# Straight program in place of loops over batches, pairs and tiles, and a reordered prologue

### What does this kernel compute?

```python
xn = _layernorm(x, axis=-1)
x = x + _L0_attn_ref(xn, Wq, Wk, Wv, Wo, bo, rel_pos_bias) + _L0_ffn_ref(xn, ...)

def _L0_attn_ref(x, Wq, Wk, Wv, Wo, bo, rel_pos_bias):   # B=16, T=512, H=16, dh=64
    q, k, v = ((x @ W).reshape(B, T, H, dh).transpose(0, 2, 1, 3) for W in (Wq, Wk, Wv))
    logits = jnp.einsum('bhqd,bhkd->bhqk', q, k)
    # _pos_bias: rel_pos_bias[:, clip(127 - (i - j), 0, 127)] where j <= i, else 0
    logits = (logits + causal[None, None] + _pos_bias(rel_pos_bias, T)[None]) / dh
    probs = jax.nn.softmax(logits, axis=-1)
    out = jnp.einsum('bhqk,bhkd->bhqd', probs, v)
    return out.transpose(0, 2, 1, 3).reshape(B, T, H * dh) @ Wo + bo

def _layer(x, wqkv, qs, ksc, wo, lg, lb, w1, b1, w2, b2):  # twice, 8 heads of 64
    q, k, v = to_heads(split(shift_token(x) @ wqkv, 3))
    q, k = rotary_xpos(l2norm(q) * qs, l2norm(k) * ksc)
    x = x + local_attention(q, k, v) @ wo                  # windows of 64, looking one back
    h = layernorm(shift_token(x)) * lg + lb
    a, g = split(h @ w1 + b1, 2)
    return x + (a * gelu(g)) @ w2 + b2
```

### What does the change do?

All three helpers emit every slot for every engine with constant numbers, without a loop; the loop over the two layers stays. In the prologue the DMAs of the bias rows go from ScalarE's queue to SP's, between the weight loads; first q, k, values and table products write to banks of their own (`ps_q0`, `ps_k0`, `ps_v0`, `ps_flip`); two of the eight table products stay ahead of the first slot and six go into the first two slots, with their copies on ScalarE; the broadcast of a table's far part goes from VectorE to GpSimd. The wait for `wo` goes from the prologue to its first use.

```diff
@@ -50,15 +50,9 @@
 def pair_slots(eng, slot, extra=0):
-    for p in range(HP):
-        slot(0, p, 0)
-    with eng.Fori(0, B // 2 - 1) as i:
+    for b in range(B):
         for p in range(HP):
-            slot(i * 2 + 1, p, 1)
-        for p in range(HP):
-            slot(i * 2 + 2, p, 0)
...
         s_x = [sem("x_loaded_even"), sem("x_loaded_odd")]
...
         @block.sync
         def _(sp):
+            def weight(n, W):
+                sp.dma_start(raw[:, n * HD:n * HD + HD], W).then_inc(s_w[n], 16)
+
+            def hankel_rows(n):
+                sp.dma_start(hankel[:, 4 * n:4 * n + 4, :],
+                             bass.AP(ext_dram.tensor, 4 * n * EXT, [[1, P], [EXT, 4], [1, 2 * P]])).then_inc(s_hank[n], 16)
+
             sp.dma_start(xb[:, 0], xv[:, 0:TT, :]).then_inc(s_x[0], 16)
-            for n, W in enumerate((Wq, Wk, Wv)):
-                sp.dma_start(raw[:, n * HD:n * HD + HD], W).then_inc(s_w[n], 16)
+            weight(0, Wq)
+            sp.wait_ge(s_ext, 3)
+            sp.dma_start(ext_dram, ext).then_inc(s_extd, 16)
+            weight(1, Wk)
+            sp.wait_ge(s_extd, 16)
+            hankel_rows(0)
+            weight(2, Wv)
+            for n in range(1, 4):
+                hankel_rows(n)
+            sp.dma_start(xb[:, 1], xv[:, TT:2 * TT, :]).then_inc(s_x[1], 16)
             sp.dma_start(wo[:], Wo.rearrange("(c p) n -> p c n", p=P)).then_inc(s_wo, 16)
-            sp.dma_start(xb[:, 1], xv[:, TT:2 * TT, :]).then_inc(s_x[1], 16)
             def turn(b, par):
...
                                  yacc[:, 2 * half:2 * half + 2, :]).then_inc(s_out[half], 16)
-            with sp.Fori(0, B // 2 - 1) as i:
-                turn(i * 2, 0)
-                turn(i * 2 + 1, 1)
-            turn(B - 2, 0)
-            turn(B - 1, 1)
+            for b in range(B):
+                turn(b, b % 2)
...
+            def far(n):
+
+                pool.wait_ge(s_tab, n + 1)
+                two = bias_tab[:, 2 * n:2 * n + 2, :]
+                nc.gpsimd.tensor_copy(two[:, :, 0:T - 2 * P],
+                                      two[:, :, T - 2 * P:T - 2 * P + 1].to_broadcast([P, 2, T - 2 * P])).then_inc(s_far, 1)
+
             scale_of(0)
...
+                far(n)
             keep(0, 0)
...
             def slot(b, p, par):
+                if isinstance(b, int) and b == 0 and p < 2:
+                    for n in range(3 * p + 2, 3 * p + 5):
+                        far(n)
                 before = lagging(b, p, par, 1)
                 if before is not None:
...
             act.dma_start(bo_b[:], bo.partition_broadcast(P)).then_inc(s_bo, 16)
-            act.wait_ge(s_ext, 3)
-            act.dma_start(ext_dram, ext).then_inc(s_extd, 16)
-            act.wait_ge(s_extd, 16)
-            for n in range(4):
-                act.dma_start(hankel[:, 4 * n:4 * n + 4, :],
-                              bass.AP(ext_dram.tensor, 4 * n * EXT, [[1, P], [EXT, 4], [1, 2 * P]])).then_inc(s_hank[n], 16)
             for n, hi in enumerate((wq_hi, wk_hi)):
                 act.wait_ge(s_w[n], 16)
                 nc.scalar.activation(hi[:], raw[:, n * HD:n * HD + HD], ACT.Copy).then_inc(s_whi[n], 1)
+
+            def table_out(n):
...
                 for a in range(2):
                     act.wait_ge(s_PV[a], at(vb, HP, 4 * half + 4 - HP))
-                nc.scalar.activation(v[:, t, half * 512:half * 512 + 512], ps_item[:], ACT.Copy).then_inc(s_Ve, 1)
+                nc.scalar.activation(v[:, t, half * 512:half * 512 + 512], src[:], ACT.Copy).then_inc(s_Ve, 1)
             xT_high(0, 0)
-            high((0, 0, 0), s_q, q_hi, s_qh)
-            high((0, 0, 0), s_k, k_hi, s_kh)
+            high((0, 0, 0), s_q, q_hi, s_qh, ps_q0)
+            high((0, 0, 0), s_k, k_hi, s_kh, ps_k0)
+            for n in range(2):
+                table_out(n)
             for n in range(3):
-                value_out((0, n, 0))
-            for n in range(H // 2):
-                act.wait_ge(s_tabp, n + 1)
-                nc.scalar.activation(bias_tab[:, 2 * n:2 * n + 2, T - 2 * P:T],
-                                     bank[4 + n % 3][:].rearrange("p (h c) -> p h c", h=2), ACT.Copy).then_inc(s_tab, 1)
+                value_out((0, n, 0), ps_v0[n])
             def slot(b, p, par):
...
+                first = isinstance(b, int) and b == 0 and p < 2
+                if first:
+                    table_out(3 * p + 2)
                 fills(1)
                 exps(0, 0)
                 if lead is not None:
                     high(lead, s_q, q_hi, s_qh)
                 exps(0, 1)
                 exps(1, 0)
+                if first:
+                    table_out(3 * p + 3)
+                    table_out(3 * p + 4)
                 fills(3)
                 exps(1, 1)
                 exps(2, 0)
...
             statistics(0, 0)
-            for n, (hi, lo) in enumerate(((wq_hi, wq_lo), (wk_hi, wk_lo))):
-                dve.wait_ge(s_whi[n], 1)
-                nc.vector.tensor_tensor(lo[:], raw[:, n * HD:n * HD + HD], hi[:].bitcast(F32),
-                                        ALU.subtract).then_inc(s_wlo[n], 1)
-                if n == 0:
-                    normalise(0, 0)
+            dve.wait_ge(s_whi[0], 1)
+            nc.vector.tensor_tensor(wq_lo[:], raw[:, 0:HD], wq_hi[:].bitcast(F32), ALU.subtract).then_inc(s_wlo[0], 1)
+            normalise(0, 0)
+            dve.wait_ge(s_whi[1], 1)
+            nc.vector.tensor_tensor(wk_lo[:], raw[:, HD:2 * HD], wk_hi[:].bitcast(F32), ALU.subtract).then_inc(s_wlo[1], 1)
             xT_low(0, 0)
-            low((0, 0, 0), s_qh, q_hi, q_lo, s_ql)
-            low((0, 0, 0), s_kh, k_hi, k_lo, s_kl)
+            low((0, 0, 0), s_qh, q_hi, q_lo, s_ql, ps_q0)
+            low((0, 0, 0), s_kh, k_hi, k_lo, s_kl, ps_k0)
             dve.wait_ge(s_wlo[2], 1)
-            for n in range(H // 2):
-                dve.wait_ge(s_tab, n + 1)
-                two = bias_tab[:, 2 * n:2 * n + 2, :]
-                nc.vector.tensor_copy(two[:, :, 0:T - 2 * P],
-                                      two[:, :, T - 2 * P:T - 2 * P + 1].to_broadcast([P, 2, T - 2 * P])).then_inc(s_far, 1)
-            dve.wait_ge(s_far, H // 2)
             def slot(b, p, par):
                 tail = lagging(b, p, par, LAG)
...
+                        if isinstance(b, int) and b == 0:
+                            dve.wait_ge(s_far, p + 1)
                     gate_dve()
                     nc.vector.tensor_tensor_reduce(
...
+                pe.wait_ge(s_hank[n // 2], 16)
+                pe.wait_ge(s_tab, max(n - 2, 0))
+                nc.tensor.matmul(ps_flip[n % 3][:], flip, hankel[:, 2 * n:2 * n + 2, :].rearrange("p h c -> p (h c)"),
+                                 start=True, stop=True).then_inc(s_tabp, 1)
+
+            def values_of(item, out=ps_item):
                 _, n, par = item
                 half, t = divmod(n, TT)
                 tok, col = slice(t * P, t * P + P), slice(half * 512, half * 512 + 512)
-                product(ps_item[:], (xT_hi[:, par, tok], xT_lo[:, par, tok]),
+                product(out[:], (xT_hi[:, par, tok], xT_lo[:, par, tok]),
                         (wv_hi[:, col], wv_lo[:, col])).then_inc(s_V, 1)
...
-            project((0, 0, 0), wq_hi, wq_lo, s_q)
-            pe.wait_ge(s_ql, 1)
+            project((0, 0, 0), wq_hi, wq_lo, s_q, ps_q0)
             pe.wait_ge(s_wlo[1], 1)
-            project((0, 0, 0), wk_hi, wk_lo, s_k)
+            project((0, 0, 0), wk_hi, wk_lo, s_k, ps_k0)
+            pe.wait_ge(s_flip, 1)
+            for n in range(2):
+                flip_rows(n)
             pe.wait_ge(s_wlo[2], 1)
-            pe.wait_ge(s_kl, 1)
             for n in range(3):
-                pe.wait_ge(s_Ve, n)
-                values_of((0, n, 0))
-            pe.wait_ge(s_flip, 1)
-            for n in range(H // 2):
-                if n % 2 == 0:
-                    pe.wait_ge(s_hank[n // 2], 16)
-                pe.wait_ge(s_tab, max(n - 2, 0))
-                nc.tensor.matmul(bank[4 + n % 3][:], flip, hankel[:, 2 * n:2 * n + 2, :].rearrange("p h c -> p (h c)"),
-                                 start=True, stop=True).then_inc(s_tabp, 1)
-            pe.wait_ge(s_wo, 16)
+                values_of((0, n, 0), ps_v0[n])
             def slot(b, p, par):
                 tail = lagging(b, p, par, LAG)
...
+                    if isinstance(yb, int) and (yb, j) == (0, 0):
+                        pe.wait_ge(s_wo, 16)
                     pe.wait_ge(s_O, at(yb, HP, 2 * g + 2))
...
+                first = isinstance(b, int) and b == 0 and p < 2
+                if isinstance(b, int) and (b, p) == (0, 0):
+                    pe.wait_ge(s_Ve, 3)
                 scores(0)
                 scores(1)
+                if first:
+                    for n in range(3 * p + 2, 3 * p + 5):
+                        flip_rows(n)
                 transposes(0)
                 transposes(1)
                 if lead is not None:
...
```

(45 more changed lines are left out.)

### What did one profiled run look like?

How to read it: one execution, slowest core, us unless ns; L and a number is a source line. 1 busy time by engine, 2 the same in 40 slices (tenths; PEclk the granted TensorE clock), 3 DMA queues, 4 the chain that set the end, 5 groups by cost and what they waited for, 6 DMA issues and landing times. The chain is left out here.

```text
span 2878.8 us, 78477 instructions
## 1 busy us (share of the span) xinstructions
PE 2673.1 (93%) x24208; PEld 2000.9 (70%) x24208; DVE 2149.5 (75%) x5783; ACT 2110.9 (73%) x6207; POOL 1597.9 (56%) x1939
## 2 busy tenths in 40 slices
PE   6999999999999999999959999999787999999786
PEld 3666666666666666666638888887676888888575
DVE  4677676776767667677749999998457999999565
ACT  5777676776767767677739999999345999999642
POOL 2434343433434344344348999997226999999521
PEclk9999999999999999999989999999899999999998
DMA  2000000000000000000031111111111111111112
GB/s 68 5 9 9 10 5 8 7 9 9 5 8 7 9 9 5 8 7 5 5 106 38 36 37 37 37 36 37 42 29 34 38 36 37 37 37 36 45 32 74
DMA packets 128405, 75.57 MB, mean 26 GB/s; under 512 B 80197, under 2 KB 110737, under 8 KB 128145
## 3 DMA queue, kind: packets, MB, share of 16 engines
q1 hardware_dynamic: 125824, 70.22, 9.9%
q10 hardware_dynamic: 2320, 2.20, 0.3%
HBM read 17.58 MB, written 8.41 MB: 9 GB/s over the span
## 5 line engine op out<-in xcount | busy, mean ns | idle before, releaser
L282 POOL TENSOR_SCALAR L<-L,rinv 128x128 f32<-128x128 f32 (+3 forms) x1024 | 522.6, 532 | 765.1 <-DVE rinv L465 765.1
L348 ACT ACTIVATE L<-L,nmax 128x128 f32<-128x128 f32 (+3 forms) x1024 | 564.9, 555 | 13.5 <-DVE nmax L452 4.3
L452 DVE CUSTOM_DVE_ANT_0 L<-bank,bias_tab 128x128 f32<-128x128 f32 (+3 forms) x1024 | 473.3, 485 | 100.6 <-PE bank L568 96.7
L860 ACT ACTIVATE f_L<-bank,f_nmax,f_rn 128x128 f32<-128x128 f32 x1024 | 458.5, 477 | 8.7 <-DVE f_nmax L987 5.2
L837 POOL TENSOR_TENSOR f_rn<-f_ssq,f_mhalf 128x16 f32<-128x16 f32 x128 | 404.4, 3160 | 32.6 <-DVE f_ssq L971 28.2
L819 POOL TENSOR_TENSOR f_qkr<-f_ab 128x256 f32<-128x256 f32 x512 | 401.4, 813 | 12.2 <-DVE f_ab L938 12.2
L589 PE MATMUL bank<-ident,L 128*128 128x128 f32 x2560 | 358.6, 280 | 2.2 <-DVE PT L214 1.0
L938 DVE TENSOR_TENSOR f_ab<-bank,f_tab 128x512 f32<-128x512 f32 x512 | 347.9, 680 | 6.7 <-ACT f_sq L850 6.7
L589 PEld LDWEIGHTS bank<-ident,L 128*128 128x128 f32 x2560 | 294.2, 144 | 45.7 <-DVE PT L214 13.0
L214 DVE COPY PT<-bank 128x512 f32<-128x512 f32 x384 | 264.8, 690 | 59.5 <-PE bank L589 56.8
L607 PE MATMUL bank<-PT,v 128*64 128x512 f32 (+3 forms) x2048 | 303.9, 439 | 0.0
(11 more groups left out here) (145 smaller groups left out, 6438.2 us busy)
## 6 DMA issues: line engine op xcount, KB each, us to landing
f_vm<-f_v SPq DMA_DIRECT2D x224, 128.0 KB, 2.3
f_hs<-xf SPq DMA_DIRECT2D x132, 32.0 KB
f_hs<-xf SPq DMA_DIRECT2D x132, 31.8 KB
xb<-in_L_attn_x SPq DMA_DIRECT2D x16, 256.0 KB, 2.8
out<-yacc SPq DMA_DIRECT2D x32, 128.0 KB, 1.8
f_hs<-xf SPq DMA_DIRECT2D x32, 128.0 KB
out<-f_acc SPq DMA_DIRECT2D x4, 1024.0 KB, 7.5
f_hs<-xf SPq DMA_DIRECT2D x32, 127.0 KB
```

The source lines that it names most:

```text
L282: nc.gpsimd.tensor_scalar(t, t, rinv[:, h % RING, a, i:i + 1], 1.0, ALU.mult, ALU.mult).then_inc(s_N, 1)
L348: nc.scalar.activation(t, t, ACT.Exp, bias=nmax[:, p % RING, a, i:i + 1], scale=-1.0, accum_out=rsum[:, p % RING, a, i:i + 1]).then_inc(s_ ...
L452: nc.vector.tensor_tensor_reduce(out=L[:, p % RING, a, LOFF[i]:LOFF[i] + (i + 1) * P], in0=ps_s[a][i % 2][:, 0:(i + 1) * P], in1=bias_tab[ ...
L860: nc.scalar.activation(L[:, ot % 2, a, k, :], ps_s[a][:, k * P:k * P + P], ACT.Exp, bias=nmax[:, ot % 2, a, k:k + 1], scale=rn[:, ot % 2, ...
```

### What were the times without the change?

| | |
|---|---|
| median of 3 runs | 2877.6 us (2874.29 to 2880.67) |
| profiled execution, its own time | 2880.57 us |
| its span in the profile | 2878.8 us |
| PE busy | 2673.1 us (93%) |
| DVE busy | 2149.5 us (75%) |
| ACT busy | 2110.9 us (73%) |
| POOL busy | 1597.9 us (56%) |
| instructions | 78477 |
| instruction queues q8 and q14 | 2.05 MB and 1.11 MB, 261 packets |

### What was expected?

The prediction took TensorE, busy almost without a break in the causal attention, and its own waits as the bound. Sum: 2877.6 - 13.8 - 1 - 9 - 2 - 1 = 2850.8 us, predicted as 2851 us, range 2838 to 2867 us.

### What happened to the run time?

The kernel now needs 2.4% less time.

The changed kernel takes 2810.47 us (median of 4 runs; 2807.99 to 2812.22) against 2877.6 us: ratio 0.9763, 95% interval 0.9751 to 0.9774, or 67 us less. The forecast was 2851 us in a range of 2838 to 2867 us. Its profiled execution took 2812.22 us, span 2810.4 us.

The account below looks back on a forecast made before the run.

Parts of the forecast that it names:

- The attention's jumps: Attention: straight code removes TensorE's six issue waits at the loop's jumps back, 2.3 us each; all 13.8 us counted as gain.
- Local attention: Two tiles take 16.36 us written out, 16.35 us over a jump, so jumps show no cost; 2 us counted for 26 jumps.
- The gated part: Gated part: 1 us from TensorE's wait at its start, and 1 us for the loops' entries and the gated part.
- TensorE's wait ahead of the stage: Start of the gated part: 6.0 us in two waits, may belong to entering its block and stays; 1 us counted.
- the loops' entries and the stage together: Loops' entries and the gated part: 1 us of gain counted.
- The prologue: Prologue: earlier first weight split, separate banks and moved table products, 9 us of gain in sum.
- an earlier split of the first weight: Prologue: with the bias rows' loads on SP, ScalarE's first weight can be split some 5 us earlier.
- q, k and values in banks of their own: Prologue: q, k and values no longer take turns in one bank, about 3 us of gain.
- moving six table products into the first slots: Prologue to slots 0 and 1: 6.9 us of TensorE work returns where TensorE is nearly full; gains perhaps 1 us.
- The rival of instruction supply: Attention and both layers: new code costs 2.3 us 48 times, adding 110 us, near 2960 us; given little, slower overall 0.05.

### Why the gain was 67 us and not 27

The main cause is that the hardware loops cost 57 us in all, measured by a straight program with the old prologue (2820.64 us against 2877.78 us), where the forecast had counted 18 us for them. The new prologue gives the other 10 us; it was not run together with the old loops. By stages of the trace the loops cost 64.6 us (31.9 + 19.6 + 13.1), of which the kernel before made up 5.8 us outside them; where was not tried.

**The attention's jumps: forecast 13.8 us, measured 31.9 us.** Of all terms this one missed by the most, 18.1 us. The forecast took TensorE's wait at the jumps, 2.3 us in each of six, as the whole price, since it was the one large wait in TensorE's list. The stop was rightly read, but more hangs on it. With the loops put back on TensorE's program alone the attention grew by 24.5 us, 13.6 us of them stops. Behind each stop the granted clock fell to 1.2 GHz for some 3.4 us, and a 512-column matmul took 0.63 in place of 0.40 us; at half speed six such stretches lose 10.2 us (an estimate). In the kernel before the clock was low for 27.3 us in all behind its six jumps, which by the same estimate loses 13.7 us, as much as the stops. That time counts as busy, so no wait row shows it. VectorE's loops alone cost 23.7 us: VectorE stops, then TensorE for want of its copy (13.0 us in six waits), and then the clock falls at four of the six. The two costs overlap, most likely because both engines jump near the same slot. A looped batch without a jump is still 0.4 us longer than a straight one (87.15 against 86.77 us); that this is register work is likely, but no run separates it.

The clock does not fall at every stop. With four batches a turn TensorE stopped 2.4 and 2.7 us at the two jumps of the attention, the clock stayed at 2.4 GHz, and the batches took 89.9 and 90.1 us, against 90.9 to 92.8 us in the kernel before. Why it stayed is open.

That the engines must refill their program at such a jump was not measured directly. The runs show that in local attention the length of the turn decides. With its turn doubled to eight tiles, TensorE stopped 3.2 us at each of 12 jumps and each cost 5 to 6.3 us, where a turn of four tiles had stopped nobody; that kernel took 2923.71 us, slower than the kernel before, with 18 jumps in place of 42. In the attention, where the turn was long already, doubling it left the stop at 2.4 to 2.7 us. The Trainium skill, Advanced Engine Details and Errata, section ISA Cache, states an instruction store of 32 KB, 128 KB on TensorE, in lines of 16 KB or 256 instructions; by these figures TensorE's holds 2048 instructions (an estimate). The trace agrees at both ends: a two-batch turn of the attention has about 2480 matmuls and weight loads (7667 + 7665 in the 1100 us from 300 to 1400 us, times 178 us a turn) and stops; a batch of local attention has 806 and does not. Eight tiles have some 1610, below that figure, and stop all the same. Their waits and register instructions, which no row counts, may carry them over it; no run tried that.

**Local attention: forecast 2 us, measured 19.6 us.** The forecast compared two tiles over a written-out boundary (16.36 us) with two over a jump (16.35 us) and found the jump free. The jump is free, but the looped boundary is not: in the straight program the same pair takes 15.67 us. The written-out pair chosen for comparison was late as well, by the same turned order as below: its product took 1.24 us. What delayed it there is open. One sample was the fault. In the loop VectorE falls back 0.17 us at a boundary, whether a jump is there or not, most likely by the register instructions for its waits, and ScalarE's part adds less than 0.1 us. Together they let a GpSimd rotation start 0.03 us ahead of a VectorE product. The product then starts 0.24 us later and takes 1.25 in place of 0.79 us, and the pipeline, in which TensorE is busy all the time, moves by these 0.7 us. Either engine's loop alone cost at most 0.7 us a layer; both together cost all 9.8 us. The Trainium skill, SBUF — State Buffer, section SBUF: two separate sides, says that VectorE (here an operation with two SBUF inputs) and GpSimd share a port pair as an exclusive lock and that the loser blocks fully; the durations agree, since whichever of the two starts second is the one that gets longer, by about 0.46 us.

**The gated part: forecast at most 2 us, measured 13.1 us.** The forecast counted 1 us for TensorE's wait ahead of the stage, which stayed at 6.0 us, and 1 us for the loops' entries and the stage together. It looked for waits of TensorE and left out SP. As read from the trace, the stage is set by a ring: normalised batch, SP's issue of the shifted loads, their landing, the next statistics. With SP's program alone looped the two parts grew by 11.4 us, and VectorE's wait for these loads by 11.3 us (77.7 to 89.0 us). Part of the cost is not in the jumps: with four batches a turn, steps without one still took 8.3 to 8.4 us, against 8.0 us in the straight program.

**The prologue: forecast 9 us, measured 9.6 us in the trace and 10.2 us by the two medians (2820.64 and 2810.47 us).** The total held; its parts did not, so this is in part luck. The forecast counted 5 us for an earlier split of the first weight, 3 us for q, k and values in banks of their own, and 1 us for moving six table products into the first slots. In the traces the split starts 7.6 us earlier (5.80 and not 13.42 us). The first scores start 20.9 us earlier (19.84 and not 40.75 us); 7.1 us of that are table products that no longer stand ahead of them, so some 6.2 us are left for q, k and values. But 11.3 us are lost again by batch 1, while the six table products (2.84 and 5.01 us) sit in the first two slots: moving them lost 4.2 us in place of gaining 1.

**The rival of instruction supply** (the code of a straight program is new in every batch, up to 110 us slower) did not appear: the queues moved 1.5 MB more and no TensorE wait for issue was added.

### What carries over to other kernels?

A hardware loop is priced by the length of its turn on each engine as much as by the number of its jumps: read the stop at one jump on every engine, and add the stretch behind it in which the clock is low, since that time hides in the busy rows. Compare the period of looped and straight batches over many batches, never one pair. An engine that only issues DMAs belongs in that comparison where loads stand in a ring.

### What was not expected of the hardware?

- TensorE's clock fell to 1.2 GHz behind a single stop of 2.2 to 2.6 us, in the kernel before about 1.3 us after it had resumed, and stayed low through some 3.4 us of full work (0.50 from 296 to 298 us). Behind like stops of 2.2 to 2.7 us in two other kernels it did not fall.
- An order that turned by about 0.03 us on VectorE and GpSimd cost 0.7 us a batch where all engines are nearly full. Each of the two slips that made it was harmless alone.
- Doubling a loop's turn from four to eight tiles made its jump cost 5 to 6.3 us in place of none.
